# Order of the gate and up matmuls of a feed-forward tile: sum by sum, or taking turns

### Which function is being tuned?

```python
x = x + attn(layernorm(x), ...)                # x: (4, 512, 512)
# feed-forward, on xt = layernorm(x) as (2048, 512); Wg, Wu: (4096, 512), Wd: (512, 4096)
vals = NVFP4_LUT[idx]                          # 4-bit codes
W = vals.reshape(N, K // 32, 32) * scales[:, :, None]
gate = einsum('th,nh->tn', xt, Wg)
up   = einsum('th,nh->tn', xt, Wu)
gelu = tanh(0.79788 * (gate + 0.044715 * gate ** 3)) * gate * 0.5 + gate * 0.5
out  = einsum('tn,hn->th', gelu * up, Wd)
x = x + out
```

### Which lines change?

The matmuls of a tile's gate sum and up sum are issued in turn, one into `BG[par]`, one into `BU[par]`. Their number, operands and sizes stay, as do the semaphores; each sum's semaphore is raised by its own last matmul.

```diff
                 s = TBS * q + tb
                 pe.wait_ge(h_prod[par], s)
-                for u, dst, done in ((GATE, BG[par], g_ps[par]), (UP, BU[par], u_ps[par])):
-                    for k in range(KT):
-                        cols = slice(512 * (k % 2) + 256 * (k // 2) + P * par,
-                                     512 * (k % 2) + 256 * (k // 2) + P * par + P)
-                        ins = split3(dst[:], (wh[par_q][:, u, cols], wl[par_q][:, u, cols]),
-                                     (x1h[:, tb, k, :], x1l[:, tb, k, :]), k == 0, k == KT - 1)
-                    ins.then_inc(done, 1)
+                for k in range(KT):
+                    cols = slice(512 * (k % 2) + 256 * (k // 2) + P * par,
+                                 512 * (k % 2) + 256 * (k // 2) + P * par + P)
+                    x_h, x_l = x1h[:, tb, k, :], x1l[:, tb, k, :]
+                    g_h, g_l = wh[par_q][:, GATE, cols], wl[par_q][:, GATE, cols]
+                    u_h, u_l = wh[par_q][:, UP, cols], wl[par_q][:, UP, cols]
+                    first, last = k == 0, k == KT - 1
+                    pe.matmul(BG[par][:], g_h, x_h, start=first, stop=False)
+                    pe.matmul(BU[par][:], u_h, x_h, start=first, stop=False)
+                    pe.matmul(BG[par][:], g_h, x_l, start=False, stop=False)
+                    pe.matmul(BU[par][:], u_h, x_l, start=False, stop=False)
+                    g_ins = pe.matmul(BG[par][:], g_l, x_h, start=False, stop=last)
+                    u_ins = pe.matmul(BU[par][:], u_l, x_h, start=False, stop=last)
+                g_ins.then_inc(g_ps[par], 1)
+                u_ins.then_inc(u_ps[par], 1)
```

### What does the profiler show before the change?

How to read it: one execution, slowest core, us unless ns; L and a number is a source line. 1 busy time by engine, 2 the same in 40 slices (tenths; PEclk the granted TensorE clock), 3 DMA queues, 4 the chain that set the end, 5 groups by cost and what they waited for, 6 DMA issues and landing times.

```text
span 1513.1 us, 18958 instructions
## 1 busy us (share of the span) xinstructions
PE 1438.5 (95%) x7120; PEld 1188.2 (79%) x7120; DVE 1056.3 (70%) x1715; ACT 408.1 (27%) x650; POOL 238.3 (16%) x137
## 2 busy tenths in 40 slices
PE   5999999999899999999999999999999999999998
PEld 4787878877777778787878778787877878787877
DVE  5677585767677686776768677776868677686844
ACT  4222132222223232222222222222222222222321
POOL 3323222323211010101101110110101010110100
PEclk9798899989999999999999999999999999999999
DMA  9000000000000010000000000000001000000002
GB/s 313 1 10 6 1 15 0 0 14 1 1 1 28 15 41 16 28 15 28 28 14 28 26 30 14 28 28 14 28 14 42 14 28 14 28 28 14 1 28 84
DMA packets 21739, 40.19 MB, mean 27 GB/s; under 512 B 2624, under 2 KB 2880, under 8 KB 21568
## 3 DMA queue, kind: packets, MB, share of 16 engines
q1 hardware_dynamic: 21696, 39.60, 7.8%
HBM read 35.40 MB, written 4.19 MB: 26 GB/s over the span
## 4 chain that ended last, share of the span: by engine, by line
issue 52%; PE 34%; POOL 5%; DVE 5%; ACT 2%; DMA 1%; SPq 0%; POOLq 0%; DVEq 0%; ACTq 0%
PE bank L884 9%; PE bank L886 8%; PE bank L885 8%; POOL wl L822 5%; PE bank L979 4%; PE bank L896 2%; PE bank L963 1%; PE bank L970 1%; DVE nt_t L479 1%; DMA w_in<-wv_dram 1%; DVE pr L669 1%; ACT vs L338 1%; DVE x1l L704 1%; PE bank L1062 0%; DVE wf L587 0%
## 5 line engine op out<-in xcount | busy, mean ns | idle before, releaser
L884 PE MATMUL bank<-x1h,wh 128*128 128x512 f32 x1024 | 400.3, 391 | 22.6 <-POOL wl L822 22.6
L886 PE MATMUL bank<-x1h,wl 128*128 128x512 f32 x1024 | 398.6, 389 | 0.0
L885 PE MATMUL bank<-x1l,wh 128*128 128x512 f32 x1024 | 398.6, 389 | 0.0
L822 POOL TENSOR_TENSOR wl<-wf,wh 128x1024 fp32r<-128x1024 f32 (+1 forms) x48 | 114.7, 2389 | 904.4 <-ACT wh L357 904.4
L884 PEld LDWEIGHTS bank<-x1h,wh 128*128 128x128 f32 x1024 | 192.3, 188 | 68.3 <-issue 23.3
L886 PEld LDWEIGHTS bank<-x1h,wl 128*128 128x128 f32 x1024 | 192.2, 188 | 40.1
L885 PEld LDWEIGHTS bank<-x1l,wh 128*128 128x128 f32 x1024 | 192.2, 188 | 39.6
L749 DVE SCALAR_TENSOR_TENSOR hx<-hx,bank 128x512 f32<-128x512 f32 x128 | 87.9, 687 | 182.7 <-ACT hx L436 182.7
L884 PE MATMUL bank<-wh,hh 128*128 128x512 f32 x512 | 200.1, 391 | 3.6 <-DVE x1l L704 3.6
L885 PE MATMUL bank<-wl,hh 128*128 128x512 f32 x512 | 199.9, 390 | 0.0
L886 PE MATMUL bank<-wh,hl 128*128 128x512 f32 x512 | 199.8, 390 | 0.0
(11 more groups left out here) (111 smaller groups left out, 1653.0 us busy)
## 6 DMA issues: line engine op xcount, KB each, us to landing
pk<-packed_dram SPq DMA_DIRECT2D x48, 256.0 KB
sc<-scales_dram SPq DMA_DIRECT2D x48, 256.0 KB
acc<-x_dram SPq DMA_DIRECT2D x4, 1024.0 KB, 12.8
out_dram<-acc SPq DMA_DIRECT2D x16, 256.0 KB, 2.2
w_in<-wq_dram SPq DMA_DIRECT2D x1, 1024.0 KB, 7.0
w_in<-wk_dram SPq DMA_DIRECT2D x1, 1024.0 KB, 9.8
w_in<-wv_dram SPq DMA_DIRECT2D x1, 1024.0 KB, 9.3
maskT<-mask_dram SPq DMA_DIRECT2D x1, 1024.0 KB, 10.5
```

What stands on the lines that cost most here:

```text
L822: nc.gpsimd.tensor_tensor(wl[par][:, bass.ds(u, 1), :].rearrange("p a w -> p (a w)"), wf[:].rearrange("p a w -> p (a w)"), wh[par][:, bass ...
L884: pe.matmul(dst, w_h, x_h, start=start, stop=False)
L885: pe.matmul(dst, w_h, x_l, start=False, stop=False)
L886: return pe.matmul(dst, w_l, x_h, start=False, stop=stop)
```

### How fast was the old version?

| | us |
|---|---|
| time, median of 3 runs (1497.96 to 1499.63) | 1499.27 |
| profiled execution, span (the only time that the profile gives for it) | 1513.1 |
| TensorE matmuls busy | 1438.5 (95%) |
| TensorE weight loads busy (overlap the matmuls) | 1188.2 (79%) |
| VectorE busy | 1056.3 (70%) |
| ScalarE busy | 408.1 (27%) |
| GpSimd busy | 238.3 (16%) |

### Did it help?

Slower: a run takes 5.4% more time than it did.

The changed kernel takes 1580.63 us (median of 4 runs, 1575.85 to 1583.75) against 1499.45 us before: 81 us more, a ratio of 1.0535 with a 95% interval of 1.0506 to 1.0563.

The account below looks back on a forecast made before the run. The prediction took TensorE to set the feed-forward's time. It added 37 us of waits for `wl`, 9 us of holds at `hl` and 2 us at the end to 1499.3, giving 1547 us, range 1532 to 1559.

Parts of the forecast that it names:

- the gate sum that ends 11 matmuls (2.5 us) later: In each tile's gate and up matmuls: gate sum ends at the 23rd of 24, not the 12th, delaying the gelu chain.
- No gain from alternate banks: Gate and up matmuls: same-bank writes cost nothing visible; the rival, 17 ns saved each, gives 52 us; faster had chance 0.03.
- Each of 15 waits for `wl`: TensorE at the start of 15 blocks: each wait grows from about 1.5 to about 4.0 us, 37 us in all.
- TensorE is held 0.3 us at `hl`: Down product in the first tile of steps that decode: late `hl` holds TensorE about 0.3 us, 30 times, 9 us.
- the adds' 0.2 of waiting: VectorE before adding four rows: 0.2 us of waiting, subtracted from the 2.2 us to spare before the down product.
- hidden the third in the wait: Third decoding step of a block: its hold at `hl` hides in the longer wait for `wl`, so only 30 holds count.
- its two terms: The 37 us of longer waits for `wl` and the 9 us of holds at `hl`.
- Two places pay: The later gate sum costs time at the next block's weights, 37 us, and the first tile of decoding steps, 9 us.
- The end gets 2 us longer: Very end of the kernel, after the last gate sum: about 2 us longer.

### Why was the prediction wrong?

It forecast 1547 us, in a range of 1532 to 1559, and 1580.6 was measured, against 1499.45 before: the way was right, the size was not. The main cause is the one it named, the gate sum that ends 11 matmuls (2.5 us) later. With the gate sum issued whole, but as late, and no taking of turns, the kernel took 1582.84 us (ratio 1.0524, 1.0469 to 1.0580, against 1.0535 for the change). What it priced wrong is what TensorE loses behind the longer pauses.

- *No gain from alternate banks.* Right. Matmuls start 0.227 us apart either way, and with the down product's four banks written in turn a block took 67.1 us, as before.
- *Each of 15 waits for `wl` (the low part of the next block's weights) grows by 2.5 us, 37 us.* The wait grew from 22.6 to 54.1 us, by 31.5: 2.1 each, as the other 0.4 us went into the hold at `hl` ahead of it. The step that failed is that this was taken for the whole price. Behind a pause of 1.5 us TensorE had gone on at full pace; behind 3.6 us its granted clock was 0.52 over the next 3 us in a block half way through (the level of 1.2 GHz, with matmuls 0.43 us apart), and 0.50 to 0.71 in all 15. With 14 matmuls put into the pause whose results nobody uses, the clock stayed at 1.00 and the time fell from 1580.6 to 1557.6 us: 23 us that the sum did not have. The Trainium skill, in TensorE: Matmul & The Clock Gate, section HAM oscillation — how this bites in real kernels, tells of tiles that start at the low clock because the wait for the next operand ahead of them was too long; this trace agrees (0.52 behind 3.6 us of waiting, 1.00 behind 1.5). The Trainium skill, in TensorE: Matmul & The Clock Gate, section A second HAM failure mode: psum-queue depth-cycling, tells of a kernel that cycles through PSUM banks and whose TensorE idles between groups of matmuls often enough for the clock to fall again and again. Here the fall goes with the idling and not with the banks: the kernel with the late gate sum and no turns had it (0.51 over 3 us), and down matmuls that cycled through four banks had the usual 0.227 us pace.
- *TensorE is held 0.3 us at `hl` (the low part of the split product), 30 times, 9 us.* The mechanism was right, the size short: 0.4 us in most steps, since the first matmul behind a hold also takes 0.33 us to the next and not 0.23. The 0.3 was partly luck. Of the 2.5 us the adds' 0.2 of waiting goes away, so by the prediction's own rows `hl` is only 0.1 us late; it ended 0.03 us late, and the 0.23 us from its end to the start of the matmul was in no term. In all three steps of 15 blocks the holds are 17 us. The prediction had hidden the third in the wait, so its two terms together were 46 and came to 49.
- *Two places pay.* A third does, at nothing in the prediction: in the first block the transposed, split activations (`x1l`) also queue behind the gelu chain on VectorE. TensorE's longest wait for them grew from 2.28 to 4.23 us, and the slow stretch behind it from 3.0 to 5.7 us. Up to the block's third `wl` it is 11.1 us longer by the two profiles; 2.5 of that is this `wl`'s own delay and 0.5 two holds, both counted above, so some 8 are new. With the gate sum late and no turns the same stretch was as long (111.1 us), so it is the late gate sum here too; the 8 us were not split further.
- *The end gets 2 us longer.* The wait of 2.1 us for the last `hl` is as forecast. In the profiled run eight slow matmuls (0.43 us apart, granted clock 0.52) followed it, so the end came to 4 us.

The sum with these sizes is 31.5 + 23 + 17 + 8 + 4 = 83.5 us, against 81 timed and 84 by equal stretches of the two profiles (11.1 up to the first block's third `wl`, 67.5 in 14 blocks, 5.5 behind them). With the wait for `wl` split, so that a block starts on the two units that its gate and up need, the changed kernel took 1500.54 us: the waits and their slow stretches go, with the 22.6 us of waiting that the kernel before had as well.

### What carries over to other kernels?

Before reordering the matmuls of two sums, ask who waits for the first of them: interleaving ends both at the end, and a chain that started half way through the tile starts late. Where TensorE already pauses once in a block, a longer pause is not priced by its length alone: read the granted clock and the pace of the matmuls behind it. A wait that covers several operands is worth splitting by who reads them: here it brought the changed kernel from 1580.6 to 1500.5 us, the time of the kernel before.

### What did the runs show of the hardware that was not expected?

Each of 15 pauses of 1.4 to 1.5 us left TensorE's granted clock at 1.00 over the next 3 us, each of 15 pauses of 3.5 to 3.7 us was followed by 0.50 to 0.71, and each of 15 with 14 spare matmuls in it, with 0.4 to 0.6 us idle, by 1.00. In between the length alone does not tell: the pause of 2.05 us for the last `hl` was followed by 0.51 in the changed kernel and by 1.00 in the kernel with the late gate sum and no turns. Useless matmuls into a bank about to be overwritten were worth 23 us of 1580.
